# A two-layer decoder on one core: the first layer's attentions on blocks of TensorE's array

## The chip, the cores and the metric

The kernel runs on one core of one Trainium2 chip. What is measured is the device time of one launch in microseconds. A core has TensorE (PE, with its weight loads shown apart as PEld), VectorE (DVE), ScalarE (ACT), GpSimd (POOL) and SyncE (SP), which only starts transfers here. TensorE writes its products to PSUM, which has 8 banks of 128 partitions x 512 float32; the other engines empty them.

## What is computed

The input `x` is 32 sequences of 128 tokens of 128 features, and there is a context of 77 tokens for each. Six blocks follow one another, each `x = layernorm(x + block(x))`. Cut to what matters:

```
L0 attention : q,k,v = split(x @ W_attn + b);  16 heads of 8 features
               att = q.k / sqrt(8) / temperature + slope_h * (key - query), causal
               y = softmax(att) @ v;  y @ W_proj + b
L0 cross attn: q = x @ Wq;  k = ctx @ Wk;  v = ctx @ Wv;  16 heads of 8 features, 77 keys
               softmax(q.k / sqrt(8)) @ v;  @ Wo + bo
L0 experts   : softmax gates, the best 2 of 8;  gelu(x @ fc_e) @ proj_e
L1 linear attention;  L1 attention on 5 sampled keys a head (gather);  L1 spiking feed-forward
```

The change is in the first two of these, the attentions of layer 0. All their arithmetic is float32.

## The kernel before

The 32 sequences are worked on in 8 groups of 4 (`B = 4`, so T = 512 tokens). A group has two halves: the first layer (x) and the second layer (y). `schedule()` writes one order of steps by hand, in which the first half of a group stands between the steps of the second half of the group before; every engine runs its own instructions in that order (`run`, `ORDER`), and semaphores join them. The steps of interest are `("a1", i)` (self-attention) and `("a2", i)` (cross attention) for i = 0 to 21, each followed by the other half's work that `schedule` gives to it. In a2 these are mostly `head` steps: five spreads (`pick`, 96x512) and gathers (`tab`, `hit`) for one head of the sampled attention.

An attention takes its 4 sequences x 4 chunks of 4 heads, so 16 chunks (`NCHUNK`). In step i of `attention`:

- TensorE: the output projection of a finished sequence (`y`), scores of chunk i (`S`), transposes of the probabilities of chunk i-4 (`PT`), values of chunk i-5 (`PV`), in this order.
- VectorE: chunk i-1. In a1 it adds the bias (L982), then takes the row maxima (L985). In a2 it takes maxima (L988) and subtracts them (L989). The instruction that empties the bank is L982 or L989. Later it divides a sequence's values by their sums (L996, L997).
- GpSimd: `mask_keys` (L853) makes for chunk i+2 four copies of the keys with all heads' features but one set to zero, so that one product of 128 contracted rows gives 4 heads' scores side by side. In a1 it also subtracts the maxima (L880). `values` (L837) adds the bias to v and lays it out in `VM`.
- ScalarE: the exponential of chunk i-2 (L702), the copy of transposes i-4 out of PSUM (L691), and after a sequence's last chunk the copy of `PV` (L718).

Scores alternate between banks 0 and 1 (`("S", s, i), i % 2`), transposes use bank 2, values bank 3. A product waits until its bank has been emptied of the product before it (`bank_free`). Values and sums come from one product: the weights `VM` of a head are 128 columns, of which 8 are its values and 8 are ones, the others zero, so that 8 heads accumulate in one area of 128 partitions: values in the lower 64, sums in the upper 64. ScalarE takes each area apart with two copies of 64x128.

All matmuls are recorded on L449 (the helper `mm`), transposes of probabilities on L493; they are told apart by their tiles (`KM,qT` scores, `pt,VM` values and sums, `early,Pq` transposes, `uT,pick` spreads, `tab,hit` gathers, `oT` output).

Of the kernel before, what the change touches and what calls it, by code (L numbers as in the profile page):

```python
# [10 lines left out]
ALU = mybir.AluOpType  # L11
# [3 lines left out]
P = 128  # L15
D = 128
H = 16
E = D // H
NKEY = 77
# [22 lines left out]
    "early": [("ident", P), ("w1_qkv", 3 * D), ("w1_o", D), ("b1_qk", 2), ("headmask", H)],  # L42
# [132 lines left out]
def decoder(nc, a, out):  # L175
    NB = a["x"].shape[0]
    G = NB // B
    with ExitStack() as ctx:  # L178
        def sb(name, shape, dt=F32):
            return ctx.enter_context(nc.sbuf_tensor(name, shape, dt))  # L180
# [67 lines left out]
        headmask = e_["headmask"]  # L248
# [24 lines left out]
        zero64 = sb("zero64", [P, HH * E])  # L273
# [15 lines left out]
        KM = sb("KM", [D, 4, HC, P])  # L289


        VM = sb("VM", [P, 2, 2, HH * P])
        Pq = sb("Pq", [P, 4, HC, P])
        mx = sb("mx", [P, 4, HC])
        PT = [sb("pt1", [P, 2, HC * P]), sb("pt2", [NKP, 2, HC * P])]
# [69 lines left out]
        km_ready = signal("masked_keys_ready", 2 * NCHUNK)  # L365
# [81 lines left out]
        def _(pe):  # L447
            def mm(o, lhsT, rhs, start=True, stop=True):
                return pe.matmul(o, lhsT, rhs, start=start, stop=stop)  # L449
# [23 lines left out]
            def attention(g, s, i):  # L473
                nk = (P, NKEY)[s - 1]
                rows = (P, NKP)[s - 1]
# [20 lines left out]
                if 5 <= i < NCHUNK + 5:  # L496
# [191 lines left out]
        def _(act):  # L688
# [4 lines left out]
            def attention(g, s, i):  # L693
# [12 lines left out]
                if 4 <= i < NCHUNK + 4:  # L706
                    k = i - 4
                    take(g, ("PT", s, k), PT[s - 1][0:nk, k % 2, :], ap(("PT", s, k))[0:nk, :])
                if i >= 8 and (i - 8) % NCH == 0:
# [88 lines left out]
        def _(pool):  # L798
# [6 lines left out]
            for zeros in VM[:, :, :, :], cT[:, :, :], w3_gate[:, :], w5_off[:, :], PT[1][:, :, :], uT[:, :, :], \  # L805
                    zero64[:, :]:
                pool.memset(zeros, 0.0).then_inc(zeroed, 1)
            pool.wait_ge(zeroed, 7)
            for slot in range(2):
                for half in range(2):  # L810
                    area1 = VM[:, slot, half, :]
                    ones = bass.AP(area1.tensor, area1.offset + HH * E, [list(area1.ap[0]), [P + E, HH], [1, E]])
                    last = pool.memset(ones, 1.0)
# [15 lines left out]
            def values(g, s, b):  # L829

                rows = (P, NKP)[s - 1]
                for half in range(2):
                    o = VM[0:rows, b % 2, half, :]
                    o = bass.AP(o.tensor, o.offset, [list(o.ap[0]), [P + E, HH], [1, E]])
                    at = slice(half * HH * E, (half + 1) * HH * E)
                    bias = b1_v[:, at] if s == 1 else zero64[0:rows, :]
                    m = pool.tensor_tensor(o, v[0:rows, b, at].rearrange("p (h e) -> p h e", e=E),  # L837
                                           bias.rearrange("p (h e) -> p h e", e=E), ALU.add)
                m.then_inc(vm_ready.sem, 1)
# [7 lines left out]
            def mask_keys(g, s, i):  # L847

                nk = (P, NKEY)[s - 1]
                b, c = divmod(i, NCH)  # L850
                if i >= 4:
                    pool.wait_ge(wr(("S", s, i - 4)), product_done(g, ("S", s, i - 4)))
                pool.tensor_tensor(KM[:, i % 4, :, 0:nk], spread_rows(kT[:, b * nk:(b + 1) * nk], HC),  # L853
                                   headmask[:, c * HC:(c + 1) * HC].unsqueeze(2).broadcast_to([P, HC, nk]),
                                   ALU.mult).then_inc(km_ready.sem, 1)

            def first(g, step):
                if step in ("prep1", "prep2"):
# [3 lines left out]
                    mask_keys(g, s, 1)  # L862
# [446 lines left out]
def constants():  # L1309
# [8 lines left out]
    for j in range(HHS):  # L1318
# [6 lines left out]
        "bias1": bias.astype(np.float32),  # L1325
# [6 lines left out]
        "headmask": (head[:, None] == np.arange(H)[None, :]).astype(np.float32),  # L1332
# [7 lines left out]
def layout(inputs):  # L1340
# [4 lines left out]
    row = lambda name: given[name].reshape(1, -1)  # L1345
    parts = {
        "ident": const["ident"], "w1_qkv": given["L0_attn_W_attn"], "w1_o": given["L0_attn_W_proj"],
# [37 lines left out]
```

## Time and profile before

| | |
|---|---|
| median of 3 runs | 2095.16 us (2088.67 to 2098.91) |
| the profiled execution, its own time | 2096.47 us |
| its span | 2094.7 us |
| mean granted TensorE clock | 0.909 |
| TensorE busy | 1795.9 us (86%) |
| VectorE busy | 1376.4 us (66%) |
| ScalarE busy | 1009.0 us (48%) |
| GpSimd busy | 632.7 us (30%) |
| scores (`KM,qT`) on TensorE | 233.5 us busy, x512 |
| values (`pt,VM`) on TensorE | 288.4 us busy, x2048 |
| `mask_keys` on GpSimd | 222.6 us busy, x256 |

Busy time of TensorE is not its time at peak: matmuls are pipelined, and one record reaches into the next. So what a kind of product costs is read from the distance between starts in a timeline. A float32 product stands as two records (passes). The stages repeat eight times, so one group is read closely: the one that starts at 687 us.

### The profile page before, as it was taken

How to read it: one execution, taken by the hardware profiler on the slowest of the kernel's cores; microseconds unless marked ns; L12 is line 12 of the kernel's file. 1: busy time of each engine (PE TensorE's matmuls, PEld its weight loads, DVE VectorE, ACT ScalarE, POOL GpSimd, SP SyncE). 2: the span in 40 equal slices, each digit the busy share in tenths (PEclk: the TensorE clock that was granted, in tenths of full speed). 3: DMA queues.
4: the chain of work that ended last, by engine and by line, in shares of the span. 5: the costliest groups of instructions: out<-in, count | busy, mean ns of one | idle time of the engine just before them, and what ended most of it. 6: DMA issues, size and time to landing. Idle time of an engine off the chain costs nothing. (4 is left out here: it accounts for less than half of the span.)

```text
span 2094.7 us, 45283 instructions
## 1 busy us (share of the span) xinstructions
PE 1795.9 (86%) x16160; PEld 1328.7 (63%) x16160; DVE 1376.4 (66%) x3215; ACT 1009.0 (48%) x1911; POOL 632.7 (30%) x915
## 2 busy tenths in 40 slices
PE   7889799987989879898899978998798987988593
PEld 4656667665767567666676666766576765766362
DVE  4545857676676667668675686766676676765565
ACT  4433466334663456524664346633476345652261
POOL 7303442054310633116320344205431072310021
PEclk9999989998999989999999989999899998999555
DMA  6000000000000000000000000000000000000000
GB/s 201 1 1 1 1 2 2 1 16 1 2 2 4 12 1 2 2 15 1 2 2 1 16 1 2 2 1 16 1 2 2 7 10 1 2 2 6 0 2 5
DMA packets 14689, 18.38 MB, mean 9 GB/s; under 512 B 1000, under 2 KB 11656, under 8 KB 14056
## 3 DMA queue, kind: packets, MB, share of 16 engines
q1 hardware_dynamic: 14440, 15.14, 2.4%
q8 instruction: 147, 2.41, 0.5%
q14 instruction: 102, 0.84, 0.1%
HBM read 13.04 MB, written 2.10 MB: 7 GB/s over the span
## 5 line engine op out<-in xcount | busy, mean ns | idle before, releaser
L781 ACT ACTIVATE hit<-ps,keys 96x512 bf16<-96x512 f32 x536 | 344.9, 680 | 119.4 <-PE ps L449 108.7
L449 PEld LDWEIGHTS ps<-tab,hit 96*128 96x128 bf16 x7680 | 298.5, 101 | 94.8 <-issue 37.1
L449 PE MATMUL ps<-uT,pick 96*96 96x512 f16 x640 | 290.8, 457 | 34.4 <-ACT hit L781 24.9
L449 PE MATMUL ps<-tab,hit 96*128 96x32 bf16 x7680 | 296.7, 180 | 0.0
L449 PE MATMUL ps<-pt,VM 96*128 96x128 f32 (+1 forms) x2048 | 288.4, 288 | 9.4 <-ACT pv L718 7.3
L906 POOL TENSOR_TENSOR scratch<-scratch 128x160 f32<-128x160 f32 x256 | 142.9, 559 | 504.0 <-DVE scratch L1190 504.0
L449 PEld LDWEIGHTS ps<-pt,VM 96*128 96x128 f32 (+1 forms) x2048 | 264.9, 203 | 16.5 <-ACT pv L718 12.6
L449 PE MATMUL ps<-xT,w_fc 128*128 128x512 f32 x512 | 243.2, 613 | 24.0 <-ACT hT L753 24.0
L753 ACT ACTIVATE hT<-ps 128x512 f32<-128x512 f32 x256 | 151.2, 597 | 233.3 <-PE ps L449 233.1
L449 PE MATMUL ps<-KM,qT 128*128 128x308 f32 (+1 forms) x512 | 233.5, 547 | 33.0 <-DVE Pq L989 11.2
L843 POOL TENSOR_TENSOR vare<-mv,power 128x4 f32<-128x4 f32 x48 | 9.7, 201 | 787.1 <-DVE mv L960 787.1
L449 PEld LDWEIGHTS ps<-w_proj,hT 128*128 128x128 f32 x2048 | 235.9, 192 | 16.3 <-issue 16.2
L1190 DVE TENSOR_TENSOR scratch<-ps,w 128x320 f32<-128x320 f32 x256 | 124.2, 487 | 181.9 <-PE ps L449 181.5
L449 PE MATMUL ps<-w_proj,hT 128*128 128x128 f32 x2048 | 237.8, 275 | 0.0
L853 POOL TENSOR_TENSOR KM<-kT,early 128x512 f32<-128x512 f32 (+1 forms) x256 | 222.6, 879 | 31.5 <-ACT kT L729 20.9
L702 ACT ACTIVATE Pq<-Pq 128x512 f32<-128x512 f32 (+1 forms) x256 | 139.4, 545 | 178.9 <-POOL Pq L880 156.9
L493 PEld LDWEIGHTS ps<-early,Pq 128*77 128x77 f32 (+1 forms) x1024 | 125.2, 147 | 137.3 <-ACT pt L691 50.3
L493 PE MATMUL ps<-early,Pq 128*77 128x128 f32 (+1 forms) x1024 | 164.2, 285 | 52.7 <-ACT pt L691 39.7
L691 ACT COPY pt<-ps 128x512 f32<-128x512 f32 (+1 forms) x256 | 148.3, 579 | 112.4 <-PE ps L493 109.8
L449 PEld LDWEIGHTS ps<-xT,w_fc 128*128 128x128 f32 x512 | 87.5, 195 | 140.9 <-ACT hT L753 99.6
L880 POOL TENSOR_TENSOR Pq<-Pq,mx 128x512 f32<-128x512 f32 x128 | 138.9, 1086 | 118.2 <-DVE mx L985 118.0
L449 PEld LDWEIGHTS ps<-KM,qT 128*128 128x128 f32 x512 | 82.3, 196 | 70.9 <-issue 26.0
(162 smaller groups left out, 2393.9 us busy)
## 6 DMA issues: line engine op xcount, KB each, us to landing
xin<-in_x_dram SPq DMA_DIRECT2D x8, 256.0 KB, 4.2
w_fc<-in_L_ffn_fc_w_dram SPq DMA_DIRECT2D x1, 2048.0 KB, 23.1
out_dram<-xs SPq DMA_DIRECT2D x16, 128.0 KB, 2.3
late<-in_late_dram SPq DMA_DIRECT2D x1, 1453.0 KB, 11.8
ctxin<-in_ctx_dram SPq DMA_DIRECT2D x8, 154.0 KB
hT<-in_mask_BxS_if_dram SPq DMA_DIRECT2D x1, 1232.0 KB, 13.9
bias<-in_c_bias_dram SPq DMA_DIRECT2D x1, 1024.0 KB, 8.7
pick<-in_c_pick_dram SPq DMA_DIRECT2D x1, 720.0 KB, 18.4
```

Source lines behind the costliest of these rows:

```text
L449: return pe.matmul(o, lhsT, rhs, start=start, stop=stop)
L493: m = pe.transpose(ap(("PT", s, k))[0:nk, n * P:(n + 1) * P], Pq[:, k % 4, n, 0:nk], ident[:, :])
L691: act.copy(dst, ap(name) if src is None else src).then_inc(em(name), 1)
L702: act.activation(Pq[:, k % 4, :, 0:nk], Pq[:, k % 4, :, 0:nk], ACT.Exp).then_inc(probs.sem, 1)
L753: act.activation(hT[:, e % 2, c, :], ap(name), ACT.Gelu).then_inc(em(name), 1)
L781: act.activation(hit[:, j % NHIT, :], ap(("hit", j))[0:NKP, :], ACT.Relu, bias=hitbias[:, :]).then_inc(em(("hit", j)), 1)
L843: pool.tensor_tensor(vare[:, :], mv[:, :, 1], power[:, 1, :], ALU.add).then_inc(done.sem, 1)
L853: pool.tensor_tensor(KM[:, i % 4, :, 0:nk], spread_rows(kT[:, b * nk:(b + 1) * nk], HC), headmask[:, c * HC:(c + 1) * HC].unsqueeze(2).bro ...
L880: pool.tensor_tensor(Pq[:, k % 4, :, :], Pq[:, k % 4, :, :], mx[:, k % 4, :].unsqueeze(2).broadcast_to([P, HC, P]), ALU.subtract)\
L906: pool.tensor_tensor(kvs[:, h % HH, 2 * p:2 * p + 2, :, :].rearrange("q b n e -> q (b n) e"), gwt[:, k % 4, :, :, 0, :].rearrange("q b n e ...
L1190: dve.tensor_tensor(gwt[:, k % 4, :, :, :, :].rearrange("q t n s e -> q t (n s) e"), src, bc(w, 2 * E), ALU.mult).then_inc(em(name), 1)
```

## The change

Heads are renumbered within the queries and keys: chunk c now holds heads c, c+4, c+8 and c+12, and the columns of the weights (and the bias of L0 attention) are permuted on loading, so that the features of one chunk lie in 32 neighbouring partitions.

- Scores: a product contracts over the 32 rows of its chunk only. One masked copy of the keys serves all four chunks of a sequence, so `KM` has one slot for each of two sequences, and `mask_keys` runs once a sequence, at steps 2, 6 and 10 for sequences 1 to 3. At even steps TensorE waits for both score banks and issues chunks i and i+1; at odd steps it issues none.
- Values and sums: for each head two products of 32 columns, one with values (`VM` 32 columns, 8 of them used at the chunk's place), one with `ones` in the same place. Head n of a chunk writes partitions 32n to 32n+31, values in columns 0 to 127 and sums in 128 to 255 of the bank.
- The copy of `PV` is one instruction of 128x256.
- In a2 the values contract over 77 keys where it was 96, and both attentions share the buffer `PT`.

```
-    km_ready = signal("masked_keys_ready", 2 * NCHUNK)
+    km_ready = signal("masked_keys_ready", 2 * B)
...
-                if i < NCHUNK:
+                if i < NCHUNK and i % 2 == 0:
                     b = i // NCH
-                    pe.wait_ge(km_ready.sem, km_ready.at(g, (s - 1) * NCHUNK + i + 1))
+                    pe.wait_ge(km_ready.sem, km_ready.at(g, (s - 1) * B + b + 1))
                     pe.wait_ge(em(("S", s, i)), bank_free(g, ("S", s, i)))
-                    mm(ap(("S", s, i))[:, 0:HC * nk], qT[:, b * P:(b + 1) * P], KM[:, i % 4, :, 0:nk])\
-                        .then_inc(wr(("S", s, i)), 1)
+                    pe.wait_ge(em(("S", s, i + 1)), bank_free(g, ("S", s, i + 1)))
+                    for k in (i, i + 1):
+                        block = slice(k % NCH * HC * E, (k % NCH + 1) * HC * E)
+                        mm(ap(("S", s, k))[:, 0:HC * nk], qT[block, b * P:(b + 1) * P], KM[block, b % 2, :, 0:nk])\
+                            .then_inc(wr(("S", s, k)), 1)
...
-                    for n in range(HC):
-                        half, r = divmod(c * HC + n, HH)
-                        m = mm(ap(name)[:, half * P:(half + 1) * P], VM[0:rows, b % 2, half, r * P:(r + 1) * P],
-                               PT[s - 1][0:rows, (i - 5) % 2, n * P:(n + 1) * P], start=(r == 0), stop=(r == HH - 1))
+                    for t in range(2):
+                        for n in range(HC):
+                            at = slice(n * HC * E, (n + 1) * HC * E)
+                            weights = (VM[0:rows, b % 2, c, n, :], ones[0:rows, c, :])[t]
+                            m = mm(ap(name)[at, t * P:(t + 1) * P], weights, PT[0:rows, (i - 5) % 2, n * P:(n + 1) * P],
+                                   start=(t == 0 and c == 0), stop=(c == NCH - 1), shared=True)
...
-                    for half in range(2):
-                        heads = slice(half * P // 2, (half + 1) * P // 2)
-                        for t in range(2):
-                            m = act.copy(pv[heads, b % 2, t, :],
-                                         ap(name)[t * P // 2:(t + 1) * P // 2, half * P:(half + 1) * P])
-                    m.then_inc(em(name), 1)
+                    act.copy(pv[:, b % 2, :, :].rearrange("p t q -> p (t q)"), ap(name)[:, 0:2 * P])\
+                       .then_inc(em(name), 1)
...
-                    if i + 2 < NCHUNK:
-                        mask_keys(g, s, i + 2)
+                    if i in (2, 6, 10):
+                        mask_keys(g, s, (i + 2) // NCH)
```

TensorE at the start of a2 in the loop, before: steps 0 and 1 issue a score product each, then come five spreads and gathers (head 2), then step 2's scores.

```order
L449 MATMUL ps<-KM,qT 128x308
L484 REGISTER_ALU
L449 MATMUL ps<-KM,qT 128x308
L574 REGISTER_ALU
L449 MATMUL ps<-uT,pick 96x512
...
L449 MATMUL ps<-tab,hit 128x32 x12
L484 REGISTER_ALU
L485 REGISTER_ALU
L449 MATMUL ps<-KM,qT 128x308
L449 MATMUL ps<-uT,pick 96x512
```

The same place in the changed kernel, where an instruction of the sequencer (L486, L487) waits for a bank.

```order
L450 MATMUL ps<-KM,qT 128x308 x2
L580 REGISTER_ALU
L450 MATMUL ps<-uT,pick 96x512
...
L450 MATMUL ps<-tab,hit 128x32 x12
L486 REGISTER_ALU
L487 REGISTER_ALU
L450 MATMUL ps<-KM,qT 128x308 x2
L450 MATMUL ps<-uT,pick 96x512
```

Step 2 now issues chunks 2 and 3 together, ahead of head 3, and step 3 issues none.

TensorE in step 5 of a2, before: scores, transposes, values, then head 7.

```order
L449 MATMUL ps<-KM,qT 128x308
L491 REGISTER_ALU
L493 MATMUL ps<-early,Pq 77x128 x4
L500 REGISTER_ALU
L501 REGISTER_ALU
L449 MATMUL ps<-pt,VM 128x128 x4
L449 MATMUL ps<-uT,pick 96x512
```

The same step in the changed kernel.

```order
L494 REGISTER_ALU
L495 REGISTER_ALU
L497 MATMUL ps<-early,Pq 77x128 x4
L505 REGISTER_ALU
L450 MATMUL ps<-PT,VM 32x128 x4
L450 MATMUL ps<-PT,ones 32x128 x4
L450 MATMUL ps<-uT,pick 96x512
```

The step has no scores, and eight products of 32 columns stand where four of 128 did.

## Rows read from the trace of the kernel before

**Rows 1.** Windows of one group: span, length, busy us (instructions) by engine, PEclk, DMA, GB/s

```profile
697.30:762.50 65.20, 53.65 (x305) 41.08 (x304) 55.41 (x103) 29.91 (x65) 35.76 (x39) 0.90 0.00 1
...
770.00:858.30 88.30, 80.66 (x1220) 64.38 (x1217) 61.74 (x136) 59.70 (x116) 31.91 (x56) 0.96 0.01 2
858.30:935.00 76.70, 72.03 (x407) 51.21 (x403) 48.44 (x135) 26.80 (x43) 3.48 (x6) 0.98 0.04 10
```

**Rows 2.** Timeline of TensorE, a1 and a2: start us, us, engine, line, tiles

```profile
704.15 1.89 PE L449 MATMUL ps<-v,scratch 128*128 128x256 f32 x8
...
797.74 0.79 PE L449 MATMUL ps<-KM,qT 128*128 128x308 f32 x2 [1.03 <-DVE Pq L989]
...
800.08 0.79 PE L449 MATMUL ps<-KM,qT 128*128 128x308 f32 x2 [0.23 <-DVE Pq L989]
...
809.60 0.69 PE L449 MATMUL ps<-KM,qT 128*128 128x308 f32 x2
...
811.92 0.48 PE L449 MATMUL ps<-late,oT 128*128 128x128 f32 x2 [0.31 <-DVE oT L997]
812.75 0.79 PE L449 MATMUL ps<-KM,qT 128*128 128x308 f32 x2 [0.34 <-DVE Pq L989]
...
817.68 0.77 PE L449 MATMUL ps<-KM,qT 128*128 128x308 f32 x2
818.29 0.60 PE L493 MATMUL ps<-early,Pq 128*77 128x128 f32 x4
818.72 1.06 PE L449 MATMUL ps<-pt,VM 96*128 96x128 f32 x8
819.62 0.69 PE L449 MATMUL ps<-KM,qT 128*128 128x308 f32 x2
```

**Rows 3.** Timeline of VectorE, a1 and a2, columns as above

```profile
705.22 0.68 DVE L982 TENSOR_TENSOR Pq<-ps,bias 128x512 f32<-128x512 f32 x1
...
709.95 0.43 DVE L1258 TENSOR_SCALAR scratch<-ps 128x256 f32<-128x256 f32 x1 [0.82 <-PE ps L449]
...
754.00 0.29 DVE L997 TENSOR_TENSOR oT<-pv,rden 128x128 f32<-128x128 f32 x1
...
799.55 0.48 DVE L989 TENSOR_TENSOR Pq<-ps,mx 128x308 f32<-128x308 f32 x1
...
810.28 1.50 DVE L997 TENSOR_TENSOR oT<-pv,rden 128x128 f32<-128x128 f32 x1
...
812.21 0.48 DVE L989 TENSOR_TENSOR Pq<-ps,mx 128x308 f32<-128x308 f32 x1
...
817.96 0.49 DVE L1190 TENSOR_TENSOR scratch<-ps,w 128x320 f32<-128x320 f32 x1 [0.20 <-PE ps L449]
818.37 0.47 DVE L988 TENSOR_REDUCE mx<-ps 128x4 f32<-128x308 f32 x1
818.87 0.48 DVE L989 TENSOR_TENSOR Pq<-ps,mx 128x308 f32<-128x308 f32 x1
```

**Rows 4.** Line 449 in a2: instruction times in ns; idle us ahead, and times

```profile
L449 PE MATMUL ps<-pt,VM x128: 273/275/377, 792.8 to 846.0; 96*128 96x128 f32 x128
...
  DVE Pq L989: 3.7, 6
...
  ACT pv L718: 2.0, 4
```

**Rows 5.** Costliest groups of the page: busy us, mean ns, idle before

```profile
L853 POOL TENSOR_TENSOR KM<-kT,early 128x512 f32<-128x512 f32 (+1 forms) x256 | 222.6, 879 | 31.5 <-ACT kT L729 20.9
...
L718 ACT COPY pv<-ps 64x128 f32<-64x128 f32 x256 | 66.4, 259 | 36.0 <-PE ps L449 33.8
```

**Rows 6.** Groups by line over the whole span, columns as above

```profile
L997 DVE TENSOR_TENSOR oT<-pv,rden 128x128 f32<-128x128 f32 x64 | 31.9, 499 | 2.2
...
L765 ACT COPY v<-ps 128x256 f32<-128x256 f32 x16 | 6.2, 389 | 0.0
```

**Rows 7.** Timeline of GpSimd in a2

```profile
810.27 1.36 POOL L853 TENSOR_TENSOR KM<-kT,early 128x308 f32<-128x308 f32 x2
```

More of the change, by code:

```diff
@@ L272, in decoder @@
         qbias1 = sb("qbias1", [P, 1])
-        zero64 = sb("zero64", [P, HH * E])
+        zero = sb("zero", [P, D])
         glen = sb("glen", [P, 3, B])
@@ L447, in _, with mm @@
         def _(pe):
-            def mm(o, lhsT, rhs, start=True, stop=True):
-                return pe.matmul(o, lhsT, rhs, start=start, stop=stop)
+            def mm(o, lhsT, rhs, start=True, stop=True, shared=False):
+                return pe.matmul(o, lhsT, rhs, start=start, stop=stop, skip_group_check=shared)
             def transpose_x(g, s, src):
@@ L474, in attention @@
                 nk = (P, NKEY)[s - 1]
-                rows = (P, NKP)[s - 1]
+                rows = (P, NKEY)[s - 1]
                 b = output_of(i)
@@ L707, in attention @@
                     k = i - 4
-                    take(g, ("PT", s, k), PT[s - 1][0:nk, k % 2, :], ap(("PT", s, k))[0:nk, :])
+                    take(g, ("PT", s, k), PT[0:nk, k % 2, :], ap(("PT", s, k))[0:nk, :])
                 if i >= 8 and (i - 8) % NCH == 0:
@@ L804, in _ @@
             pool.sem_inc(stored.sem, 32)
-            for zeros in VM[:, :, :, :], cT[:, :, :], w3_gate[:, :], w5_off[:, :], PT[1][:, :, :], uT[:, :, :], \
-                    zero64[:, :]:
+            for zeros in VM[:, :, :, :, :], cT[:, :, :], w3_gate[:, :], w5_off[:, :], ones[:, :, :], uT[:, :, :], \
+                    zero[:, :]:
                 pool.memset(zeros, 0.0).then_inc(zeroed, 1)
             pool.wait_ge(zeroed, 7)
[L809 to L813, printed above, removed]
+            for c in range(NCH):
+                last = pool.memset(ones[:, c, c * E:(c + 1) * E], 1.0)
             last.then_inc(zeroed, 1)
@@ L829, in values, with mask_keys @@
             def values(g, s, b):
[L831 to L839, printed above, removed]
+                rows = (P, NKEY)[s - 1]
+                o = VM[0:rows, b % 2, :, :, :]
+                o = bass.AP(o.tensor, o.offset, [list(o.ap[0]), [HC * HC * E + E, NCH], [HC * E, HC], [1, E]])
+                by_chunk = lambda t: t.rearrange("p (j c e) -> p c j e", j=HC, c=NCH)
+                bias = b1_v[:, :] if s == 1 else zero[0:rows, :]
+                pool.tensor_tensor(o, by_chunk(v[0:rows, b, :]), by_chunk(bias), ALU.add).then_inc(vm_ready.sem, 1)
+            def mask_keys(g, s, b):
+                nk = (P, NKEY)[s - 1]
+                if b >= 2:
+                    last = ("S", s, (b - 1) * NCH - 1)
+                    pool.wait_ge(wr(last), product_done(g, last))
+                pool.tensor_tensor(KM[:, b % 2, :, 0:nk], spread_rows(kT[:, b * nk:(b + 1) * nk], HC),
+                                   blockmask.unsqueeze(2).broadcast_to([P, HC, nk]), ALU.mult)\
+                    .then_inc(km_ready.sem, 1)
             def inverse_deviation(g, var, done, n):
@@ L1324, in constants @@
         "ident": np.eye(P, dtype=np.float32),
-        "bias1": bias.astype(np.float32),
+        "bias1": bias.reshape(P, HC, NCH, P).transpose(0, 2, 1, 3).reshape(P, H, P).astype(np.float32),
         "ramp": np.tile(np.arange(-NS // 2, NS - NS // 2 - 1, dtype=np.float32), (P, H)),
@@ L1331, in constants @@
         "rank8": np.tile(np.arange(NE, 0, -1, dtype=np.float32), (P, 1)),
-        "headmask": (head[:, None] == np.arange(H)[None, :]).astype(np.float32),
+        "blockmask": (head[:, None] % HC == np.arange(HC)[None, :]).astype(np.float32),
         "block4": np.concatenate([block, block], 1),
@@ L1352, in layout @@
         "b5_tab": np.concatenate([row("L1_xattn_bk"), row("L1_xattn_bv")], 1),
-        "w2_q": given["L0_xattn_Wq"], "w2_k": given["L0_xattn_Wk"], "w2_v": given["L0_xattn_Wv"],
+        "w2_q": given["L0_xattn_Wq"][:, order], "w2_k": given["L0_xattn_Wk"][:, order], "w2_v": given["L0_xattn_Wv"],
         "w2_o": given["L0_xattn_Wo"], "w4_q": given["L1_attn_w_qkv"].T[:, 0:D],
```

27 lines of the change are left out of this document (11 added, 16 removed).

## The prediction, made before the changed kernel had run

> **What bounds the kernel now.** Eight groups of four sequences pass through the same stages, about 248 us each, so I read one group (687 to 935 us) and multiply by eight. I read first the stage windows, then the timelines of TensorE and VectorE in one group, then the groups of the costliest instructions. The page's chain that ended last is of no use here: it covers a few per cent of the span. The windows [rows 1] show three long stages. The first attention (a1, 65.2 us) has VectorE at 55.4 and TensorE at 53.7: VectorE also computes the other half's sample places there, and is the tighter one. The second attention (a2, 88.3 us) has TensorE at 80.7, with ScalarE and VectorE near 60: TensorE is the bound, since its gathers for the other half stand between the attention's products. The third stage (76.7 us) holds the experts, which the change doesn't touch. So a us of TensorE counts fully in a2 and partly in a1; a us of VectorE counts in a1; GpSimd (35.8 and 31.9 us) and ScalarE count nowhere by their busy time, only by what waits for one result of theirs.
>
> **What a chunk costs TensorE.** In a plain step of a2 the scores begin at 817.68, the transposes at 818.29, the values at 818.72 and the next scores at 819.62 [rows 2]. A float32 product is two passes through the array: 4 products stand as x8. Eight passes of 128 columns take 0.90 us, 0.11 each; the two passes of 308 columns take 0.52 to 0.61 us, 0.26 each and a little around them. Passes start in program order, one at a time.
>
> **The values and sums.** Four products of 128 columns (8 passes) become eight of 32 columns (16 passes). Nothing in this trace runs on a part of the array, so I bound it. If four heads ran truly at once, the 16 passes would take the time of four, 0.44 us; if nothing overlapped, 16 x 0.11 = 1.76. I take a value between: the two passes of one product use the same block and must follow each other (as in rows 2), and the next head's first pass stands behind both in program order. So a head's first pass can run beside the previous head's second, never beside its first: 16 passes take 9 turns, 0.98 us. That is 0.09 more than the 0.89 of before, 16 x 0.09 = **+1.4 us** in a2.
> **The scores.** By the same argument the pair of chunks takes 3 turns in place of 4: 0.26 saved for each of 8 pairs, **-2.1 us** in a2 (ends: nothing saved; 0.52 each, -4.2).
>
> **The wait that the pairing adds.** This is the term that decides. Scores alternate between two PSUM banks. Before, step i needed only that VectorE had read chunk i-2, a step earlier. Now an even step i issues chunks i and i+1 together, ahead of its own transposes and values, and so needs chunk i-1 read; VectorE does that in its own step i, behind the other half's work of step i-1. TensorE can't reach its transposes, values or the next gathers until then. After a block of gathers the price can be read directly: TensorE is through at 817.68 [rows 2]; VectorE then weighs the last gather (817.96), reduces the chunk (818.37) and subtracts (818.87, 0.48), done at 819.3 [rows 3]. The wait is **1.6 us**, where before there was none. It comes at steps 2, 4, 12 and 14 of a2: +6.4. At step 6 VectorE lags further, since scores and mix of a quarter come between: before, chunks 6 and 7 were issued at 797.74 and 800.08 after 1.03 and 0.23 us of waiting [rows 2], and chunk 5 is read by 800.0 (799.55 and 0.48) [rows 3]; both must now stand behind that: about +2.7. At step 8 TensorE's own values cover nearly all (+0.2). At step 10 chunk 9 is read at 812.7 (812.21 and 0.48), behind a division [rows 3], while TensorE could begin near 809.6 plus what it is late: a wait of 2.6, less the 0.5 and 0.56 us of idle time that stand in its row around 811.92 and 812.75 before [rows 2]: +1.6. Sum **+10.9 us** in a2. Queued behind each wait are transposes, values and five spreads with their gathers; ScalarE's copies and VectorE's next weights wait for those.
>
> **What else moves.** GpSimd masks keys 4 times in place of 16 in each attention: 192 of 256 instructions of 879 ns go [rows 5]. No engine waits long for them, but they slow VectorE: the multiplication of L997 takes 0.29 us alone (754.00) and 1.50 us (810.28) beside two maskings (810.27) [rows 3, 7], and 499 ns in the mean of 64 [rows 6], so 13 us in all. For all its lines I take an estimate of 30 us, of which most may go, 3 us a group, 2 to 3 of them in a1. I count -0.5 in a2, since VectorE isn't the bound, and what it is worth in a1 below. ScalarE's four copies of 259 ns [rows 5] become one of 128x256; a copy of that shape takes 389 ns [rows 6]. So a PV evacuation falls from 1.07 to about 0.4 us. In a2, TensorE waited 2.0 us for it in four places [rows 4] (-1.6), and the last one lies on the path (-0.6): -2.2. The one addition for each batch element in place of two, the narrower key rows (77 for 96) and the small constants change nothing that is waited for. Sum of a2: 1.4 - 2.1 + 10.9 - 0.5 - 2.2 = **+7.5 us**.
>
> **a1.** VectorE is busy without a gap for long stretches, so a TensorE that waits for it costs nothing of itself. What costs is what VectorE then gets late. At step 4 the products of keys and values for the other half (704.15, 1.89) [rows 2] come to stand behind the wait for chunk 3, which VectorE reads at 705.22 to 705.9 [rows 3]; scores (3 turns, 1.28), transposes (0.43) and those products (1.8) end near 709.5, 3.5 late. VectorE, which needed the next product at 709.95 and waited 0.82 for the one there [rows 3], comes to run about 2.5 us late. Against it stand the 2 us or so that GpSimd no longer takes from it and 0.6 of the last evacuation. I count **0**, with ends of -2 and +3.
>
> **Sum.** 8 x 7.5 = 60 us. On the profiled execution's own 2096.5 us (span 2094.7) that is 2156; it stands 1.3 above the median of 2095.2, so I say **2155 us**, 2.8% slower. With the ends of a1 and of the waits (8 to 12 us) this case spans 2110 to 2200.
>
> **Rivals.** (1) Four heads do run at once, and so do both chunks of scores. Then a values step falls by 0.54 us and a pair by 0.26 more: 8.6 + 2.1 in a2. Some of it only lengthens the waits for VectorE; with about 9 effective, a2 is 1.5 us shorter, a1 another 1.5 at its end, where TensorE stands alone: 8 x -3 = -24, **2072 us**, faster. It decides if values take under 0.7 us a chunk. For it: the program puts eight instructions in different blocks. Against: the order of passes. The Trainium skill speaks for it (TensorE: Matmul & The Clock Gate, Part 3: three column tiles gave 2.38 times the rate), but the same section says that matmuls start and end strictly in program order, which with two passes for each product gives my turns; the trace agrees on the order.
> (2) Each change between whole-array and block products costs the emptying of the array. A pass lasts 275 ns [rows 4] and its successor starts after 110, so up to 0.165 us each; with six changes for two chunks, 48 a stage, that is 8 us in a2 and perhaps 4 in a1: 96 us more at the most, **2250**; with half of that 2200. No row shows such a change, and I take it at 0 in the forecast. The Trainium skill states this rule (TensorEngine Tiling (Array Packing), Key Properties: changing the mode drains the engine); no run so far shows it.
> (3) Column blocks don't overlap: values take 1.76 us, 0.78 more than my turns, 12.5 in a2 and 6 in a1, and scores gain nothing (2): 20 x 8 = 160 on top, **2315**.
> (4) The granted clock falls more often. It is 0.90 and 0.96 in these stages [rows 1]; TensorE that idles 1.6 us five times more in a2, or uses fewer rows, may lose it. At 0.90 in a2 the stage is some 3 us longer: +24, 2180.
>
> **How the numbers follow.** Forecast 0.48; rival 1 0.25; rival 2 0.12; rival 3 0.08; rival 4 0.07. The range of 2050 to 2240 leaves out rival 3, the top of rival 2 and the far tail of rival 1. A measurement of this kernel can tell about 0.5% (10 us) from no change. Faster by more: rival 1 and a small part of the forecast's lower tail, where the waits are mostly covered, less what of rival 1 ends near zero: 0.25. Within: 0.12. Slower: 0.63.
>
> **What would show it.** In the profile after: the timeline of TensorE in a2 should show scores that begin 1.6 us after the last gather at steps 2, 4, 12 and 14, with VectorE's L989 form as releaser; waits of TensorE for VectorE's reading of scores of 10 us a group where it was 3.7 [rows 4]; the distance from a chunk's first values pass to what follows near 0.98 (0.44 for rival 1, 1.76 for rival 3); a gap between the kinds of products for rival 2; a1 near 65 and a2 near 96 us. I am wrong if a2 isn't longer, or is longer with those waits short.

## The result and the profile after

| | before | after |
|---|---|---|
| median | 2097.03 us | 2390.82 us (2388.49 to 2396.67, 4 runs) |
| ratio, 95% interval | | 1.1423 [1.14, 1.1447] |
| the profiled execution, its own time | 2096.47 us | 2396.67 us |
| mean granted TensorE clock | 0.909 | 0.704 |

The change makes the kernel 14.2% slower. The forecast was 2.8% slower (2155), and the time lies 151 us above its range. What is to be explained is mostly the extra 236 us.

The page after shows it in two lines, busy time of TensorE and its granted clock in 40 slices:

```profile
PE 2016.1 (84%) x18208; PEld 1301.9 (54%) x18208; DVE 1353.1 (57%) x3215; ACT 981.3 (41%) x1719; POOL 453.6 (19%) x659
...
PEclk7579755986559775698557875588755887559755
```

TensorE is busy 220 us more than before, and the clock is at 5 tenths in stretches that come back with every group. 5 tenths is the lower of its two levels, 1.2 GHz. The windows of one group after, a1, a2 and the third stage (columns as in [rows 1]), put it in its place:

```profile
793.90:868.55 74.65, 56.91 (x435) 35.17 (x433) 53.19 (x103) 27.34 (x53) 24.39 (x26) 0.73 0.00 1
...
876.20:994.60 118.40, 105.72 (x1348) 67.50 (x1344) 61.24 (x136) 58.85 (x104) 22.79 (x40) 0.54 0.01 2
994.60:1071.70 77.10, 72.45 (x407) 51.32 (x402) 48.85 (x138) 26.81 (x43) 3.48 (x6) 0.97 0.04 10
```

a2 went from 88.3 us at a clock of 0.96 to 118.4 at 0.54; a1 from 65.2 to 74.65; the third stage stays. Single groups differ a little, so the experiments are compared by the means over six groups of the profiled execution. a2 and the third stage begin and end at the same products as in rows 1. a1 begins here some 3 us earlier, at the transposes of the context, so that before has 68.4 us where the bounds of rows 1 give 65.4; only its differences between kernels are used. The labels e1 to e12 are the runs told below.

| kernel | median us | a1 us, clock | a2 us, clock |
|---|---|---|---|
| before | 2095 | 68.4, 0.92 | 89.6, 0.94 |
| after | 2391 | 75.9, 0.75 | 121.4, 0.51 |
| e1 pair, whole rows, old values | 2347 | 77.7, 0.90 | 113.4, 0.83 |
| e2 after, one chunk a step | 2339 | 68.5, 0.85 | 119.2, 0.52 |
| e3 new values alone | 2088 | 67.0, 0.88 | 90.9, 0.88 |
| e4 row-block scores alone | 2274 | 66.8, 0.92 | 112.9, 0.69 |
| e5 e2 on 64 rows | 2368 | 70.5, 0.85 | 121.8, 0.50 |
| e6 pair, whole rows, new values | 2342 | 75.2, 0.87 | 114.9, 0.74 |
| e7 e1, pair issued later | 2220 | 73.8, 0.91 | 102.0, 0.86 |
| e8 after, pair issued later | 2292 | 72.5, 0.76 | 113.0, 0.52 |
| e9 e2, transposes twice | 2236 | 67.5, 0.92 | 105.5, 0.80 |
| e10 before, transposes twice | 2133 | 69.1, 0.95 | 93.0, 0.95 |
| e11 new values in a1 alone | 2110 | 67.0, 0.88 | 92.8, 0.89 |
| e12 e2, scores twice | 2467 | 73.1, 0.91 | 125.4, 0.58 |

The third stage has 77.0 to 77.6 us in all of them.

**The steps that the forecast named.** The timeline of TensorE in a2 after has the waits as forecast:

```profile
884.88 0.79 PE L450 MATMUL ps<-KM,qT 32*128 32x308 f32 x4 [1.48 <-DVE Pq L984]
...
895.10 1.40 PE L450 MATMUL ps<-KM,qT 32*128 32x308 f32 x4 [1.57 <-DVE Pq L984]
...
913.16 1.40 PE L450 MATMUL ps<-KM,qT 32*128 32x308 f32 x4 [1.57 <-DVE Pq L984]
```

L984 is the subtraction that was L989, and L977 the addition of the bias that was L982. There are six such waits in this a2, 9.4 us. Over the whole span the waits for VectorE's reading of scores are these (us in total, times, longest):

```profile
PE ps L450 <- DVE Pq L984: 71.9, 49, 2.1
PE ps L450 <- DVE Pq L977: 65.5, 33, 2.6
```

The same rows come from TensorE's timeline at full clock in a1 (first four) and at half clock in a2 (last three):

```profile
822.34 1.13 PE L450 MATMUL ps<-KM,qT 32*128 32x512 f32 x4
823.40 0.66 PE L497 MATMUL ps<-early,Pq 128*128 128x128 f32 x4
823.99 0.43 PE L450 MATMUL ps<-PT,VM 128*32 128x128 f32 x8
824.23 0.40 PE L450 MATMUL ps<-PT,ones 128*32 128x128 f32 x8
...
905.35 1.11 PE L497 MATMUL ps<-early,Pq 128*77 128x128 f32 x4
906.40 0.66 PE L450 MATMUL ps<-PT,VM 77*32 77x128 f32 x8
906.83 0.66 PE L450 MATMUL ps<-PT,ones 77*32 77x128 f32 x8
```

Read the starts. Eight passes with values take 0.24 us (823.99 to 824.23), where two passes took 0.22 before (0.11 each): four heads run at once. In the records the first passes of the four heads start 7 ns apart, from 823.985, and the second passes 7 ns apart again, from 824.118. The pair of scores takes 1.06 us (822.34 to 823.40), where two products one after the other would be some 1.7 (0.26 for a pass of 308 columns makes 0.43 for 512, four times): both chunks run at once too. But transposes take 0.59 us (823.40 to 823.99), where 0.43 stood before [rows 2].

In a2 a pair takes 0.72 us at full clock (884.88 to 885.60), hardly more than the 0.71 of a single row-block chunk in e9. At half clock these products take nearly twice as long: 0.43 for 0.24, 1.05 for 0.59. The spreads and gathers, which the change doesn't touch and which fill most of a2, are stretched too, by less. The next rows are a pair of them just ahead of 885.9 us, where the granted clock falls, and just behind:

```profile
882.08 0.42 PE L450 MATMUL ps<-uT,pick 96*96 96x512 f16 x1
...
882.69 0.42 PE L450 MATMUL ps<-uT,pick 96*96 96x512 f16 x1
...
886.17 0.64 PE L450 MATMUL ps<-uT,pick 96*96 96x512 f16 x1
...
886.97 0.64 PE L450 MATMUL ps<-uT,pick 96*96 96x512 f16 x1
```

A block takes 0.61 us and then 0.80. Windows of the two parts of this a2 show the granted clock at 1.00 up to 885.9 and at 0.50 from there to the end:

```profile
876.20:885.90 9.70, 6.60 (x89) 3.86 (x86) 3.99 (x8) 4.69 (x9) 4.77 (x8) 1.00 0.01 2
885.90:994.60 108.70, 99.12 (x1262) 63.65 (x1260) 57.25 (x128) 54.16 (x95) 18.03 (x32) 0.50 0.01 2
```

In the 9.7 us before the fall TensorE made two pairs of scores on row blocks and waited 0.75, 0.87 and 1.48 us. Whether the row blocks or the waits matter, this trace can't say; the runs can.

**What GpSimd and ScalarE gave.** Groups by line over the span after:

```profile
L843 POOL TENSOR_TENSOR KM<-kT,early 128x512 f32<-128x512 f32 (+1 forms) x64 | 55.9, 874 | 30.8 <-ACT kT L731 23.9 <-PE ps L450 6.9
...
L721 ACT COPY pv<-ps 128x256 f32<-128x256 f32 x64 | 23.9, 374 | 33.6 <-PE ps L450 33.5
L992 DVE TENSOR_TENSOR oT<-pv,rden 128x128 f32<-128x128 f32 x64 | 19.5, 305 | 2.2
```

64 maskings for 256, a copy of 374 ns for four of 259 [rows 5], and VectorE's multiplication at 305 ns for 499 [rows 6]: VectorE is 23 us less busy. TensorE's waits for that copy, 2.0 us in the a2 of before [rows 4], are gone from the a2 after. What these are worth in the time isn't shown.

### The profile page after: what moved, and what is told of

The parts are those of the page before. It is cut to its first block and busy times, and to the rows that moved or that the text cites. A ratio compares the mean times of both kernels' runs of the same rounds, so it can differ in the third digit from the quotient of the medians.

```text
span 2394.8 us, 48783 instructions
## 1 busy us (share of the span) xinstructions
PE 2016.1 (84%) x18208; PEld 1301.9 (54%) x18208; DVE 1353.1 (57%) x3215; ACT 981.3 (41%) x1719; POOL 453.6 (19%) x659
## 5 line engine op out<-in xcount | busy, mean ns | idle before, releaser
L450 PEld LDWEIGHTS ps<-tab,hit 96*128 96x128 bf16 x7680 | 332.4, 111 | 161.4 <-issue 157.8
L450 PE MATMUL ps<-uT,pick 96*96 96x512 f16 x640 | 395.7, 621 | 17.4 <-ACT hit L783 11.9
L697 ACT COPY PT<-ps 128x512 f32<-128x512 f32 (+1 forms) x256 | 149.2, 583 | 418.5 <-PE ps L497 417.2
L497 PE MATMUL ps<-early,Pq 128*77 128x128 f32 (+1 forms) x1024 | 259.5, 401 | 62.0 <-ACT PT L697 42.9
L450 PE MATMUL ps<-KM,qT 32*128 32x308 f32 (+1 forms) x512 | 180.9, 795 | 151.1 <-DVE Pq L984 71.9
L497 PEld LDWEIGHTS ps<-early,Pq 128*77 128x77 f32 (+1 forms) x1024 | 172.8, 211 | 193.1 <-issue 102.2
L450 PEld LDWEIGHTS ps<-KM,qT 32*128 32x128 f32 x512 | 54.6, 257 | 196.6 <-DVE Pq L984 76.2
L977 DVE TENSOR_TENSOR Pq<-ps,bias 128x512 f32<-128x512 f32 x128 | 87.8, 686 | 119.6 <-PE ps L497 66.9
L450 PE MATMUL ps<-PT,VM 77*32 77x128 f32 (+1 forms) x2048 | 153.8, 389 | 0.1
L450 PE MATMUL ps<-PT,ones 77*32 77x128 f32 (+1 forms) x2048 | 151.3, 384 | 0.0
```

What stands on the lines that cost most here:

```text
L450: return pe.matmul(o, lhsT, rhs, start=start, stop=stop, skip_group_check=shared)
L497: m = pe.transpose(ap(("PT", s, k))[0:nk, n * P:(n + 1) * P], Pq[:, k % 4, n, 0:nk], ident[:, :])
L697: act.copy(dst, ap(name) if src is None else src).then_inc(em(name), 1)
L977: dve.tensor_tensor(Pq[:, k % 4, :, :], src, bias1[:, c * HC:(c + 1) * HC, :], ALU.add)\
```

## The experiments

The theories that the runs were to tell apart were three: the pairing's waits (W), row-block scores (R), and the values' column blocks (V). The recorded expectations call the first theory W, and R and V together theory C.

**The values alone.** e3 is the kernel after with scores as before, over 128 rows, one chunk a step, and with a masking per chunk:

```
-                    for k in (i, i + 1):
-                        block = slice(k % NCH * HC * E, (k % NCH + 1) * HC * E)
-                        mm(ap(("S", s, k))[:, 0:HC * nk], qT[block, b * P:(b + 1) * P], KM[block, b % 2, :, 0:nk])\
-                            .then_inc(wr(("S", s, k)), 1)
+                    mm(ap(("S", s, i))[:, 0:HC * nk], qT[:, b * P:(b + 1) * P], KM[:, i % 4, :, 0:nk])\
+                        .then_inc(wr(("S", s, i)), 1)
```

> Values and sums on column blocks as in the changed kernel, scores as before: over 128 rows, one chunk a step, masks for each chunk. Theory W: clock as before, time 2080 to 2100 us (a chunk's transposes and values took 1.33 us at the full clock in the changed kernel, as much as before). Theory C, if it is the 32 columns: clock near 0.6 in the cross attention, near 2300 us; if it is the 32 rows: clock as before, near 2090 us.

Measured 2088.28 us, ratio 0.9975 [0.9943, 1.0007]: no difference that can be told. The timeline of TensorE in a2 of e3:

```profile
796.51 0.77 PE L450 MATMUL ps<-KM,qT 128*128 128x308 f32 x2
797.11 0.60 PE L494 MATMUL ps<-early,Pq 128*77 128x128 f32 x4
797.64 0.43 PE L450 MATMUL ps<-PT,VM 77*32 77x128 f32 x8
797.88 0.40 PE L450 MATMUL ps<-PT,ones 77*32 77x128 f32 x8
798.29 0.79 PE L450 MATMUL ps<-KM,qT 128*128 128x308 f32 x2
```

A chunk takes 1.78 us where it took 1.94 [rows 2]. Values and sums fell from 0.90 to 0.65: twice 0.24 and 0.17 for the change back to whole-array work. The transposes rose from 0.43 to 0.53. So the 0.42 that full overlap saves leaves 0.16 a chunk, 2.6 us in a2. It isn't in the time: a2 has 90.9 us for 89.6, at a clock of 0.88 for 0.94. a1 is 1.4 us shorter. The time came out as expected, and V by itself is no cause of the loss; beside row-block scores it is another matter, as shown below.

e11 keeps the new values in a1 and puts the old ones back in a2, in the hope of keeping just that 1.4:

```
+                    if s == 1:
                         for t in range(2):
                             for n in range(HC):
...
+                    else:
+                        for n in range(HC):
+                            half, r = divmod(n * NCH + c, HH)
+                            m = mm(ap(name)[:, half * P:(half + 1) * P], VM2[0:rows, b % 2, half, r * P:(r + 1) * P],
```

> The kernel before with the new values and sums (column blocks, one copy) in the first attention alone; the second attention keeps the old values, scores contract over 128 rows, one chunk a step, in both. By e3_new_values the first attention gains 1.4 us a group and the second loses 1.3: if both belong to the values of their own stage, this gives 2094 - 8 x 1.4, about 2083 us. If the first stage's gain is a shift of work that the second gives back, it comes out within 5 us of 2094.

Measured 2109.88, ratio 1.0061 [1.0039, 1.0083]: slower by 0.6%, and both expectations missed. a1 kept its 1.4 us, and a2 lost 3.2 at a clock of 0.89. Its values there contract over 77 rows where before had 96; whether that lowers the clock wasn't tried.

**Row-block scores.** e2 is the kernel after without the pairing:

```
-                if i < NCHUNK and i % 2 == 0:
+                if i < NCHUNK:
...
-                    pe.wait_ge(em(("S", s, i + 1)), bank_free(g, ("S", s, i + 1)))
-                    for k in (i, i + 1):
-                        block = slice(k % NCH * HC * E, (k % NCH + 1) * HC * E)
+                    block = slice(i % NCH * HC * E, (i % NCH + 1) * HC * E)
```

> The changed kernel, but with one chunk of scores at each step, as before, on its 32 rows; nothing is paired, so TensorE needs only the chunk before the last read. Values and sums stay on column blocks. Theory W: the waits are gone, the clock is back near 0.95 in the cross attention, time near 2090 us. Theory C: the waits are gone but the clock stays near 0.55, and the time is 10 us a group less than the changed kernel's at the most, 2300 to 2330 us.

e4 has the same scores, with the masking once a sequence, while values stay products of 128 columns; in a2 they contract over 77 rows, as in e11, where before had 96:

```
-                    mm(ap(("S", s, i))[:, 0:HC * nk], qT[:, b * P:(b + 1) * P], KM[:, i % 4, :, 0:nk])\
+                    block = slice(i % NCH * HC * E, (i % NCH + 1) * HC * E)
+                    mm(ap(("S", s, i))[:, 0:HC * nk], qT[block, b * P:(b + 1) * P], KM[block, b % 2, :, 0:nk])\
```

> Scores over 32 rows, one chunk a step and unpaired, values and sums as before in products of 128 columns. Theory W: clock as before, near 2090 us. Theory C, if it is the 32 rows: clock near 0.6 in the cross attention, near 2300 us; if it is the 32 columns: near 2090 us. If it takes both kinds, this one and the run with new values alone lie between, each near 2200 us.

e5 is e2 with products over 64 rows in place of 32 (two masked copies a sequence):

```
+                    block = slice(c // 2 * 64, c // 2 * 64 + 64)
+                    mm(ap(("S", s, i))[:, 0:HC * nk], qT[block, b * P:(b + 1) * P],
+                       KM[block, b % 2 * 2 + c % 2, :, 0:nk]).then_inc(wr(("S", s, i)), 1)
```

> As the run with one chunk of scores a step on 32 rows and values on column blocks (2339 us, clock 0.52 in the cross attention), but the scores contract over 64 rows: the masks of two chunks of a sequence are kept apart, so GpSimd makes two for each sequence. With 128 rows that program took 2088 us at 0.92. Theory R (how many rows a score product uses moves the granted clock): between the two, 2150 to 2250 us, clock 0.65 to 0.8 in the cross attention. Rival (what costs the clock is that scores are on a block at all, by the change of mode and its gaps): as with 32 rows, 2320 to 2350 us.

e2: 2338.69, 1.1172 [1.113, 1.1214]. e4: 2274.13, 1.0861 [1.079, 1.0932]. e5: 2368.19, 1.1291 [1.1254, 1.1328]. The windows of one a2, of e2 first:

```profile
863.20:981.90 118.70, 116.19 (x1349) 71.78 (x1345) 61.47 (x136) 58.91 (x104) 22.81 (x40) 0.52 0.01 2
```

and of e4:

```profile
828.40:939.10 110.70, 105.35 (x1219) 78.78 (x1216) 60.33 (x136) 60.33 (x116) 23.37 (x44) 0.71 0.01 2
```

TensorE is busy 116.19 of 118.70 us in e2, at half clock: there is hardly a wait left, and 245 of the 294 us that after loses are lost. In the time, e2 came out a little above theory C's 2300 to 2330 us, and e4 near the 2300 that it gave for the 32 rows. So R holds without any pairing: e4 loses 180 us with it, of which the 77 rows can explain some 16 (e11). Twice the rows don't mend it: e5, with 64, takes 29 us more than e2 with 32, where theory R expected 2150 to 2250; the rival, that it matters that scores are on a block at all, gave 2320 to 2350, nearer but low too.

The values do count beside row-block scores: e2 takes 65 us more than e4, with a clock of 0.52 for 0.69 in a2, though the same values alone (e3) cost nothing. The causes don't add up one by one.

**The pairing.** e1 is the kernel before, with whole-array scores and the old values, and only the pairing added:

```
-                if i < NCHUNK:
+                if i < NCHUNK and i % 2 == 0:
...
+                    pe.wait_ge(em(("S", s, i + 1)), bank_free(g, ("S", s, i + 1)))
+                    for k in (i, i + 1):
+                        mm(ap(("S", s, k))[:, 0:HC * nk], qT[:, b * P:(b + 1) * P], KM[:, k % 4, :, 0:nk])\
```

> The kernel before, with one edit: TensorE issues the scores of chunks i and i+1 together at even steps, on the whole array and with the old masks, so it waits as the changed kernel does; values and everything else are as before. The changed kernel runs the cross attention at a granted clock of 0.54 where it was 0.96. Theory W (the new waits of some 1.6 us cost the clock): the clock falls here too, to about 0.6 in the cross attention, and the time is near 2350 us. Theory C (products on parts of the array cost the clock, whatever the waits): the clock stays near 0.9 and the waits cost only themselves, 10 us a group, near 2180 us.

Measured 2347.03, 1.1225 [1.1165, 1.1286]: the time that theory W expected, but with a clock of 0.83 in a2, nearer to theory C's 0.9 than to W's 0.6. TensorE's waits over the span in e1 (there L991 is the subtraction in a2, L984 the addition of the bias in a1), and below them those of VectorE for the transposes (L495):

```profile
PE ps L449 <- DVE Pq L991: 98.7, 53, 3.9
PE ps L449 <- DVE Pq L984: 61.1, 29, 4.0
...
DVE mx L990 <- PE ps L495: 71.1, 35, 3.5
...
DVE Pq L984 <- PE ps L495: 48.9, 26, 4.1
```

and its a2 in the window:

```profile
855.20:968.80 113.60, 92.96 (x1220) 73.42 (x1217) 62.61 (x136) 59.77 (x116) 31.42 (x56) 0.83 0.01 2
```

In a2 the waits are 98.7 / 8 = 12.3 us a group. 1.6 of it stood there before (1.03, 0.23 and 0.34 in rows 2), so 10.7 are new, where 10.9 were forecast. The rest of the 23.8 us goes to the clock, as an estimate from the table: TensorE lost 0.06 x 89.6 = 5.4 us of clock before and 0.17 x 113.4 = 19.3 in e1, 13.9 more. 10.7 + 13.9 = 24.6, against 23.8 measured. So a wait costs about twice its length here. a1 is 9.3 us longer, with 7.6 us of waits a group and almost the same clock.

The two lower rows are a second wait that comes with the pairing. The probabilities have four buffers (`Pq[:, k % 4]`), so VectorE may write chunk k only when TensorE has transposed chunk k-4 (`dve.wait_ge(wr(("PT", s, k - 4)), ...)`), and these transposes now stand behind the pair, which itself waits for VectorE. Before, VectorE waited 10.2 us (a2) and 8.5 us (a1) for transposes over the whole span.

The clock behaves differently in e1 and e2. In the a2 of e1 that is shown it falls seven times, for at most 10.2 us each; the first fall is at 865.2, as early in the stage as in the kernel after, but the clock is back at 868.7. In the a2 of e2 it falls once, at 868.9, and stays at half for 116 us. The Trainium skill (TensorE: Matmul & The Clock Gate, HAM oscillation) explains a clock that keeps falling by TensorE waiting between its products; e1 agrees in kind, with seven waits for VectorE of 0.19 to 3.92 us, 13.8 us in that a2; e2 doesn't, since its clock stays low without such waits.

e6 adds the new values to e1 (whole-row pairs with column-block values):

```
-                        block = slice(k % NCH * HC * E, (k % NCH + 1) * HC * E)
-                        mm(ap(("S", s, k))[:, 0:HC * nk], qT[block, b * P:(b + 1) * P], KM[block, b % 2, :, 0:nk])\
+                        mm(ap(("S", s, k))[:, 0:HC * nk], qT[:, b * P:(b + 1) * P], KM[:, k % 4, :, 0:nk])\
```

> The changed kernel, its scores still paired, but contracted over all 128 rows, with a mask for each chunk as before. Theory R with the waits as a second cause: the waits alone (old values) gave 2347 us, so near 2340, clock 0.8 in the cross attention where the changed kernel has 0.54: 50 us less than the changed kernel's 2391. Rival (the waits are all, rows nothing): 2390 us and 0.54.

Measured 2341.64, 1.1157 [1.1106, 1.1208], as expected: with whole-row scores the values change nothing in the time here either, though a2 has a clock of 0.74 for 0.83.

e7 and e8 move the pair behind the transposes and values of its own step, e7 in e1 and e8 in the kernel after, so that TensorE does those while VectorE reads:

```
-                if i < NCHUNK and i % 2 == 0:
-                    b = i // NCH
...
                 if 4 <= i < NCHUNK + 4:
...
                         m.then_inc(wr(name), 1)
+                if i < NCHUNK and i % 2 == 0:
+                    b = i // NCH
...
```

> Scores paired on the whole array as in the run that took 2347 us, but in an even step TensorE issues them behind the transposes and values of that step, so that some 1.3 us of its own work stand ahead of the wait. Theory W (the waits cost time and clock): steps 6 to 14 wait 1.3 us less each, steps 2 and 4 as before; 2230 to 2290 us and a clock of 0.88 or more in the cross attention. Rival (the pairing costs by something else than the length of the wait, such as VectorE being fed in pairs): no better than 2330 us.

> The changed kernel with the same edit: the pair of scores on 32 rows behind the transposes and values of its step. Theory R: the shorter waits don't bring the clock back, since the run without any pairing had 0.52; 2320 to 2360 us. Theory W: the clock comes back to 0.8 or more, 2200 to 2250 us.

e7: 2220.08, 1.059 [1.0549, 1.0631]. e8: 2292.15, 1.0909 [1.0851, 1.0967]. Both are faster than expected. Half of the pairing's loss goes in e7, so W is a cause too: TensorE waits 55.6 and 34.7 us over the span where e1 had 98.7 and 61.1, and VectorE waits for transposes 9.0 and 2.1 us where e1 had 71.1 and 48.9. e7 shortens both waits, so it doesn't tell them apart. In e8 a2 stays at a clock of 0.52, though its waits for the subtraction are 17.8 us in all where after has 71.9.

W alone costs 253 us (e1), R with the values 245 (e2), both together 294: they don't add. One reason is that at half clock TensorE reaches the pair later, and a part of the waits is covered: those for the subtraction are 71.9 us in the kernel after and 98.7 in e1.

**Is it the clock?** If e2 loses by the clock and not by its products, then at full clock its a2 should be as long as that of before. Nothing lets me set the clock, but work can be added. e9 is e2 with each chunk's four transposes issued twice; e10 is the kernel before with the same edit:

```
-                    for n in range(HC):
+                    for n in (*range(HC), *range(HC)):
                         m = pe.transpose(ap(("PT", s, k))[0:nk, n * P:(n + 1) * P], Pq[:, k % 4, n, 0:nk],
```

> e2_single_block with every set of four transposes of a chunk issued twice (32 sets a group more, whole-array work of 0.43 us at full clock, 0.87 at half; the result is the same). Theory A (TensorE's granted clock is at half in the second attention because the score products on a row block leave too little whole-array work there): more whole-array work brings the clock back. The granted clock of the second attention rises from 0.52 to 0.8 or more, and that stage, though it holds 7 us more of products, falls from 119 to about 100 us: 2338.7 - 8 x 19 + 8 x 4 in the first attention, about 2220 us. Theory B (the fall belongs to the row-block products or the changes of mode themselves, whatever else is there): the clock stays near 0.52, the sets cost 0.87 us each, 14 us in the second attention and 2 to 4 in the first: 2338.7 + 8 x 17, about 2475 us.

> The kernel before with every set of four transposes of a chunk issued twice: the price of the doubling by itself at whole-array scores. Both theories: granted clock of the second attention stays near 0.94, 16 sets of 0.43 us there, 6.9 us, less what TensorE's idle time takes; in the first attention VectorE is the tighter engine and some 2 us are added: 2094 + 8 x 8, about 2155 us.

e12 doubles another product of e2, the row-block scores:

```
-                    mm(ap(("S", s, i))[:, 0:HC * nk], qT[block, b * P:(b + 1) * P], KM[block, b % 2, :, 0:nk])\
-                        .then_inc(wr(("S", s, i)), 1)
+                    for _ in range(2):
+                        m = mm(ap(("S", s, i))[:, 0:HC * nk], qT[block, b * P:(b + 1) * P], KM[block, b % 2, :, 0:nk])
+                    m.then_inc(wr(("S", s, i)), 1)
```

> e2_single_block with every score product on its 32-row block issued twice (the second overwrites the first; the result is the same): 16 products a stage more, two passes of 0.26 us each at full clock, 0.5 at half, which is about as much TensorE time as the second set of transposes of e9_single_block_twice, but of work on a row block. Theory A (the clock came back in e9 because of whole-array work): here it stays near 0.52 and each product costs about 1.0 us more, 16 us in the second attention and 3 to 5 in the first: 2338.7 + 8 x 20, about 2500 us. Theory B (it came back because TensorE had more work of any kind, so that its pauses grew shorter): the granted clock of the second attention rises to 0.7 or more, and the time falls below 2338.7, to about 2250 us.

e9 has 2235.6 us (2164.0 to 2261.17, 4 runs), so **it is faster than e2 with more work**: by 103 us in the medians, and its slowest run is still 70 below e2's fastest (2331.68). e10 has 2132.54, 1.0187 [1.0167, 1.0208], so the doubling itself costs 38 us, less than the 61 expected. e12 has 2466.88, 1.1787 [1.1744, 1.1831]: 128 us more than e2. Three a2 stages of e9, in one execution (2218.19 us):

```profile
304.60:396.10 91.50, 85.87 (x1410) 61.73 (x1407) 59.87 (x136) 56.50 (x103) 22.84 (x40) 0.97 0.01 2
554.40:654.20 99.80, 95.19 (x1411) 65.49 (x1408) 60.13 (x136) 57.35 (x103) 22.82 (x40) 0.82 0.01 2
809.70:937.40 127.70, 123.43 (x1407) 81.30 (x1404) 61.27 (x136) 58.44 (x103) 22.80 (x40) 0.58 0.01 2
```

One of e10:

```profile
277.90:370.40 92.50, 86.67 (x1283) 71.21 (x1279) 61.99 (x136) 59.73 (x115) 31.91 (x56) 0.96 0.01 2
```

Two of e12:

```profile
341.50:476.60 135.10, 132.59 (x1380) 82.35 (x1376) 61.47 (x136) 59.05 (x104) 22.80 (x40) 0.51 0.01 2
639.30:754.10 114.80, 112.14 (x1380) 72.30 (x1376) 60.47 (x136) 58.28 (x103) 22.81 (x40) 0.65 0.01 2
```

This is the decisive view. The same instructions take 91.5 us at a clock of 0.97 and 127.7 at 0.58. At 0.97 the stage with row-block scores and column-block values is no longer than e10's with whole-array work (92.5). So at full clock the new products cost this stage nothing, and the clock costs all. An estimate for e2: 91.5 less the 3.4 that the doubling costs in a2 (93.0 - 89.6) would be 88.1 at full clock, against 119.2: 31.1 a group, 249 us in eight, and e2 lost 245.

e9 hit its 2220 nearly, but not as a steady state: some groups are at full clock and others not, and so its runs spread widely. e12 speaks for theory A by the price, since more row-block work made the kernel slower; but its clock did rise, to 0.65 in every second group, so A's "stays near 0.52" is not quite so. That whole-array work brings the clock back and row-block work far less is shown for these two doublings of about the same TensorE time (0.43 and 0.52 us a chunk); what the chip goes by is not. One rival is open: a row-block chunk also brings changes between block and whole-array work, each with a short pause, and neither doubling adds or removes such a change. So the 32 rows and the changes around them aren't told apart as the reason for the low clock.

## Why the prediction was wrong

**The step that failed is the clock.** The forecast worked out every term at the granted clock of before, 0.96 in a2 [rows 1], and left the clock to rival 4, with a chance of 0.07 and a price of 3 us a group "at 0.90". The clock came out at 0.51, and its price at some 24 us a group in a2: 31.8 measured, less the 7.5 of the forecast. The rival named both triggers, idling and fewer rows, and took neither to its end: the clock has two levels, and a stage that is mostly on the lower one takes some 40% longer (127.7 us at 0.58 for 91.5). The trace of before could have bounded that price, since its own a2 stages differ in clock:

```profile
267.50:360.30 92.80, 85.16 (x1218) 66.16 (x1215) 61.77 (x136) 59.91 (x115) 31.91 (x56) 0.89 0.01 2
...
518.50:609.70 91.20, 83.56 (x1219) 65.58 (x1215) 61.80 (x136) 59.69 (x115) 31.93 (x56) 0.91 0.01 2
...
1016.20:1104.40 88.20, 80.55 (x1216) 64.30 (x1213) 61.73 (x136) 59.63 (x115) 31.93 (x56) 0.96 0.01 2
```

That is 4.6 us for 0.07 of clock, which bears out the rival's 3 us at 0.90, and in proportion gives an estimate of 30 us a stage at 0.51. The chance was put at 0.07 though there was a row for neither side: nothing in the trace of before shows row-block products, and so nothing excluded it.

- **The pairing's wait (+10.9 a group in a2): right in place and size.** 10.7 new in e1, whose a2 shown has 1.48, 1.57, 3.92, 0.19, 3.54, 1.57 and 1.48 us at steps 2 to 14; the 3.92 at step 6, less the 1.26 of before, is the 2.7 forecast. At the half clock of the kernel after it is 9.4 us, 1.48 to 1.69 at each of six places. That the idle time costs about as much again by the clock was not seen.
- **a1 (0, ends -2 and +3): wrong.** It is 7.5 us longer, and with the pair alone 9.3 (e1). The reason given was that VectorE is busy for long stretches. It isn't once TensorE waits for it; the two wait in turn, and the forecast left out that VectorE needs the transposes behind the pair. TensorE in a1 after, and VectorE behind it (both timelines):

```profile
804.15 2.08 PE L450 MATMUL ps<-KM,qT 32*128 32x512 f32 x4 [2.50 <-DVE Pq L977]
```

```profile
807.31 0.69 DVE L977 TENSOR_TENSOR Pq<-ps,bias 128x512 f32<-128x512 f32 x1 [2.49 <-PE ps L497]
```

  TensorE waits 2.50 us for chunk 3 to be read, then makes the pair in 2.01 (half clock) and the transposes of chunk 0 behind it, done at 807.27. VectorE, which needs the buffer of chunk 0 for chunk 4, waits 2.49 for these transposes (L497). In that a1 it waits four times in this way, 8.1 us.
- **Values (9 turns, 0.98 us): wrong.** Four heads run at once, as rival 1 had it, 0.48 us for 16 passes. The forecast let the second pass of a head hold up the next head's first pass; the records show the four first passes 7 ns apart and the four second ones behind them. **Scores (3 turns for 4): wrong too**, both chunks run at once, 1.06 us where three turns of 0.43 would be 1.28.
- **The change of mode (taken at 0): wrong, and rival 2 had it.** 0.10 to 0.17 us are added where block and whole-array products meet (0.53 and 0.59 for 0.43 us of transposes, 0.17 behind the values of e3), about the 0.165 given as the upper end. The Trainium skill's rule (TensorEngine Tiling (Array Packing), Key Properties) is that a change of tiling mode drains the engine; the trace agrees. With row-block scores this eats what the overlap gives: at full clock the a2 of e9 has 91.5 us for the 92.5 of e10. So rivals 1 and 2 are both real mechanisms, and neither decides the time.
- **GpSimd (-0.5) and the copy (-2.2): the instructions fell as forecast**; what they are worth can't be read from the time.
- The direction (0.63 for slower) held, for a reason of which the forecast had only the smaller part.

## What to carry over

Before a change takes rows of the array away from TensorE or lets it idle, read the granted clock of the stage and price the lower level for the whole stage: a small idle time or a narrower product can cost far more than its own length, and unchanged work pays most of it. When a kernel is slower than the sum of its parts, look at the clock first, and test it with redundant whole-array work: if more work makes it faster, the products aren't the cause. Pairing products across two alternating buffers removes the slack of one step, and other engines may need what stands behind the pair. Keeping the pair behind the other work halved its loss here (e7); more buffers weren't tried.

## What the runs showed that was not expected

- Adding 32 sets of transposes a group took 103 us away in the medians (2338.7 to 2235.6).
- In one execution, the same instructions of a stage take from 91.5 to 127.7 us, at granted clocks from 0.97 to 0.58.
- Score products over 64 rows cost no less than those over 32 (2368 and 2339 us).
- Float32 products in four column blocks run fully at once, the two passes of each in step: 8 passes in 0.24 us.
- Column-block values cost nothing beside whole-row scores (e3, e6) and 65 us beside row-block ones (e2 against e4).
- New values alone save 0.16 us of TensorE a chunk and nothing of the time (0.9975): in a2 the granted clock fell from 0.94 to 0.88. None of the 12 kernels is faster than the one before by more than its interval.
